# Flamingo block with experts: attention scores kept in PSUM, with mask and maximum put in by matmul

### What is the reference?

```python
q = _split_heads(query @ Wq.T + bq)            # query is the layernorm of x
k = _split_heads(key_in @ Wk.T + bk)           # key_in is ctx_1024
v = _split_heads(value @ Wv.T + bv)            # value is ctx_1024
scores = jnp.einsum('bhqd,bhkd->bhqk', q, k) / jnp.sqrt(jnp.float32(D_K))
scores = jnp.where(pm == 0, jnp.float32(-1000000000.0), scores)
scores = scores + src_mask
p_attn = jax.nn.softmax(scores, axis=-1)
x = jnp.einsum('bhqk,bhkd->bhqd', p_attn, v)
...
x = x + jnp.tanh(g_xattn[0]) * (x_att @ Wo.T + bo)
# then: router over 8 experts, the best two per token, expert FFNs, a shared FFN, layernorm, residual
x = x + jnp.tanh(g_ffn[0]) * _L0_ffn_ref(_layernorm(x, axis=-1), ...)
```

### What was edited?

- Scores stay in PSUM, in pairs of banks (1,024 columns, one for each tile in turn). The query tile holds eight heads in two selections instead of four in four groups, and a score matmul reads 64 rows and writes 64 rows, with 256 columns: eight for a tile, as before, but with 64 rows of input instead of 128.
- The mask is added by four matmuls of 512 columns in fp32r, with the identity as weights (mask split in a high and a low part, half of the heads each). VectorE takes the negated maxima from PSUM and splits them in two parts, and four more such matmuls add them. ScalarE's exp reads PSUM.
- VectorE's mask addition and GpSimd's subtraction go; keep, mask and bias work moves from GpSimd to VectorE, spread over the four steps of a quad with the layernorm and routing steps. GpSimd is left with the scatters, which are all issued in the attention stage.
- The context comes transposed, so its transposes and their copy go. q is written by two activations of 128 rows instead of four of 32. The feeding matmuls share one bank instead of two.
- The order on each engine is another (the output projection is three steps behind, not four), and the loops are written out.

```diff
+    m.pairs = [ctx.enter_context(nc.psum_tensor(f"pair{i}", [P, 1024], F32)) for i in range(4)]
+    m.banks = [m.pairs[i // 2][:, i % 2 * 512:(i % 2 + 1) * 512] for i in range(8)]
...
-        sc_ps, pt_ps = banks[0:2], banks[2:4]
-        fa_ps, fb_ps, att_ps, out_ps = banks[4:8]
+        sc_ps = m.pairs[0:2]
+        pt_ps = banks[4:6]
+        f_ps, ao_ps = banks[6:8]
+        att, tot, proj = (ao_ps[:, i * P:(i + 1) * P] for i in range(3))
+        PRE = 3 * P
 
...
+                sp.dma_start(cT[:, par, :], a["ctx_T"][:, bass.ds(q * QW, QW)]).then_inc(done, 16)
...
-            def scores(n, u, par, q, h):
-                if u == 0 and h == 0:
-                    need(pe, q_ready, q, per=NG, total=NQ)
+            pe.wait_ge(setup_pool, 5)
+
+            def scores(n, u, par, q):
+                if u == 0:
+                    need(pe, q_ready, q, per=2, total=NQ)
                     need(pe, k_ready, q, per=HG, total=NQ)
-                need(pe, masked, n - 1, per=2, k=h + 1)
-                for g in (2 * h, 2 * h + 1):
-                    for b in range(2):
-                        i = pe.matmul(sc_ps[h][b * S:(b + 1) * S, (g % 2) * 256:(g % 2) * 256 + 256],
-                                      qg[:, par, g, u * P + b * S:u * P + (b + 1) * S],
-                                      kbd[:, par, 2 * u + b].rearrange("p j k -> p (j k)"), start=True, stop=True)
-                i.then_inc(scores_done, 1)
+                    need(pe, mask_step, q, per=MASK_STEPS, total=NQ)
+                need(pe, exped, n - 2)
+                ps = sc_ps[u % 2]
+                for s in range(2):
+                    for half in range(2):
+                        rows = slice(64 * half, 64 * half + 64)
+                        at = half * 512 + s * 256
+                        for b in range(2):
+                            pe.matmul(ps[S * b:S * b + S, at:at + 256],
+                                      qg[rows, par, s, u * P + S * b:u * P + S * b + S],
+                                      kbd[rows, par, 2 * u + b].rearrange("p j k -> p (j k)"),
+                                      start=(s == 0), stop=False, skip_group_check=True)
+                for half in range(2):
+                    for part in range(2):
+                        i = pe.matmul(ps[:, half * 512:(half + 1) * 512].rearrange("p (h k) -> p h k", k=S),
+                                      ident_r[:, :].bitcast(F32R), wide_mask(part, par, u),
+                                      start=False, stop=False, skip_group_check=True)
+                i.then_inc(masked, 1)
+
+            def subtract(n, u):
+                need(pe, max_split, n, per=2)
+                ps = sc_ps[u % 2]
+                for half in range(2):
+                    for part in range(2):
+                        top = mx_hl[:, part, u % 2, half * 8:half * 8 + 8].bitcast(F32R)
+                        i = pe.matmul(ps[:, half * 512:(half + 1) * 512].rearrange("p (h k) -> p h k", k=S),
+                                      ident_r[:, :].bitcast(F32R), top.unsqueeze(2).broadcast_to([P, H // 2, S]),
+                                      start=False, stop=(part == 1), skip_group_check=True)
+                i.then_inc(subbed, 1)
 
             def turn(n, u):
...
+            def step(j):
+                for v in range(2 * QT):
+                    par, u = v // QT, v % QT
+                    q = j * 2 + par
+                    n = j * 2 * QT + v
+                    if u == 1 and exists(q - 3, NQ):
+                        need(pe, aT_ready, n - 3)
+                        need(pe, x2_ready, n - 4)
+                        prefix(q - 3)
+                    if exists(n - 3, NT):
+                        project_out(n - 3, (u - 3) % QT)
+                    if exists(n, NT):
+                        scores(n, u, par, q)
+                    feed_a(u, par, q)
+                    if exists(n - 2, NT):
+                        if u == 2:
+                            need(pe, v_ready, q, per=4, total=NQ)
+                        if u == 1 and exists(q - 3, NQ):
+                            need(pe, pref_copied, q - 3, per=2, total=NQ)
+                        values(n - 2, (u - 2) % QT, par if u >= 2 else 1 - par)
+                    if exists(n - 1, NT):
+                        turn(n - 1, (u - 1) % QT)
+                    feed_b(u, j, par, q)
+                    if exists(n, NT):
+                        subtract(n, u)
...
+            def maxima(n, u):
+                need(ve, masked, n)
+                need(ve, subbed, n - 2)
+                ve.tensor_reduce(mx[:, u % 2, :], sc_ps[u % 2][:, :].rearrange("p (h k) -> p h k", k=S),
+                                 X, ALU.max, negate=True).then_inc(maxed, 1)
+
+            def max_high(n, u):
+                need(ve, maxed, n)
+                ve.tensor_copy(mx_hl[:, 0, u % 2, :].bitcast(F32R), mx[:, u % 2, :]).then_inc(max_split, 1)
+
+            def max_low(n, u):
+                need(ve, max_split, n, per=2, k=1)
+                ve.tensor_tensor(mx_hl[:, 1, u % 2, :].bitcast(F32R), mx[:, u % 2, :], mx_hl[:, 0, u % 2, :],
+                                 ALU.subtract).then_inc(max_split, 1)
 
...
-            def add_mask(n, u, par, q, h):
-                if h == 0:
-                    need(ve, turned, n - QT, per=2)
-                    need(ve, mask_ready, q, total=NQ)
-                need(ve, scores_done, n, per=2, k=h + 1)
-                ve.tensor_tensor(prob[:, u, h * 512:(h + 1) * 512].rearrange("p (h k) -> p h k", k=S),
-                                 sc_ps[h][:, :].rearrange("p (h k) -> p h k", k=S),
-                                 mask[:, par, u, :].unsqueeze(1).broadcast_to([P, H // 2, S]),
-                                 ALU.add).then_inc(masked, 1)
-
-            def maxima(n, u):
-                need(ve, masked, n, per=2)
-                ve.tensor_reduce(mx[:, u, :], prob[:, u, :].rearrange("p (h k) -> p h k", k=S),
-                                 X, ALU.max).then_inc(maxed, 1)
...
+            def kept_keys(j, par, q):
+                p2 = quad_loaded(ve, j, par, 1)
+                need(ve, kT_ready, q, total=NQ)
+                ve.tensor_scalar(keep[:, :], pad_k[:, p2, :], 0, 0.0, ALU.is_equal, ALU.is_equal).then_inc(keep_ready, 1)
+
+            def masks(i, j, par, q):
+
+                p2 = 1 - par
+                if i == 0:
+                    quad_loaded(ve, j, par, 1)
+                    need(ve, mask_step, q, per=MASK_STEPS, total=NQ)
+                    ins = ve.tensor_scalar(mask[:, :, :], pad_q[:, p2], 0, NEG, ALU.is_equal, ALU.mult)
+                else:
+                    need(ve, mask_step, q + 1, per=MASK_STEPS, k=i, total=NQ)
+                if i == 1:
+                    ins = ve.tensor_tensor(mask[:, :, :], mask[:, :, :], srcm[:, :].unsqueeze(1).broadcast_to([P, QT, S]),
+                                           ALU.add)
+                elif i == 2:
+                    ins = ve.tensor_copy(mask_hl[:, 0, p2].bitcast(F32R), mask[:, :, :])
+                elif i == 3:
+                    ins = ve.tensor_tensor(mask_hl[:, 1, p2].bitcast(F32R), mask[:, :, :], mask_hl[:, 0, p2],
+                                           ALU.subtract)
+                ins.then_inc(mask_step, 1)
+
+            def add_bias(q):
+                need(ve, xn_ready, q, per=QT, total=NQ)
+                xs = x_all[:, cols_of(q * QT, QT)].rearrange("p (t d) -> p t d", t=QT)
+                ve.tensor_tensor(xs, xs, bo_row[:, :].unsqueeze(1).broadcast_to([P, QT, D]),
+                                 ALU.add).then_inc(xb_ready, 1)
+
+            def norms_and_routes(*which):
+                def run(j, par, q, at):
+                    for kind, i in which:
+                        if kind == "n" and q + at <= NQ + 1:
+                            norms(i, q + at, (par + at) % 2)
+                        if kind == "r" and exists(q + at - 3, NQ):
+                            route_a(i, q + at - 3)
+                return run
+
...
+                        ac.activation(prob[:, (u - 1) % 2, :], sc_ps[(u - 1) % 2][:, :], ACT.Exp).then_inc(exped, 1)
...
+                        for s in range(2):
+                            ac.activation(qg[:, 1 - par, s, :], f_ps[:, :], ACT.Identity, bias=cols[:, 3 + s:4 + s],
+                                          scale=cst[:, C_SEL + s:C_SEL + s + 1]).then_inc(q_ready, 1)
...
-                    if exists(n, NT):
-                        need(po, maxed, n)
-                        ps = prob[:, u, :].rearrange("p (h k) -> p h k", k=S)
-                        po.tensor_tensor(ps, ps, mx[:, u, :].unsqueeze(2).broadcast_to([P, H, S]),
-                                         ALU.subtract).then_inc(subbed, 1)
-                    if u == 0 and exists(q + 1, NQ):
-                        p2 = quad_loaded(po, j, par, 1)
-                        need(po, kT_ready, q, total=NQ, apart=True)
```

(194 more changed lines are left out.)

380 lines of the change are left out of this document (141 added, 239 removed).

### Where does the old version spend its time?

The page is one execution under the profiler, slowest core; times in us unless marked ns, Lnnn a source line. Parts: engine busy times, 40 slices in busy tenths (PEclk is TensorE's granted clock), DMA queues, the critical chain, the costliest instruction groups (busy, mean ns, idle before and its releaser), DMA issues. The chain is left out here.

```text
span 922.1 us, 25499 instructions
## 1 busy us (share of the span) xinstructions
PE 701.0 (76%) x7818; PEld 556.0 (60%) x7819; DVE 725.7 (79%) x2244; ACT 535.4 (58%) x1099; POOL 485.9 (53%) x422
## 2 busy tenths in 40 slices
PE   1879788777877887788787300999999999979880
PEld 1556565455555554555555200989999999966560
DVE  5689989999999899988998570786666666655998
ACT  1777676558656765676554200655656566536983
POOL 6445466675667566756655372355665566550000
PEclk9899999999999999999998655899999999998995
DMA  4311022202221222130001172122222222224642
GB/s 108 74 46 39 30 63 68 55 31 74 66 53 38 66 66 54 34 92 28 16 30 37 47 249 78 48 68 77 72 77 77 75 77 72 77 60 138 182 138 91
DMA packets 90406, 66.22 MB, mean 72 GB/s; under 512 B 17008, under 2 KB 79728, under 8 KB 90352
## 3 DMA queue, kind: packets, MB, share of 16 engines
q1 hardware_dynamic: 69152, 35.49, 15.3%
q0 software_dynamic: 8448, 17.45, 5.8%
q10 hardware_dynamic: 12752, 12.58, 4.1%
HBM read 38.21 MB, written 23.09 MB: 66 GB/s over the span
## 5 line engine op out<-in xcount | busy, mean ns | idle before, releaser
L1193 POOL DMA_INDIRECT expert_results<-y,dest x136 | 144.0, 1059 | 125.2 <-DVE y L1160 104.2
L834 POOL TENSOR_TENSOR prob<-prob,mx 128x1024 f32<-128x1024 f32 x64 | 121.5, 1899 | 150.3 <-DVE mx L536 150.3
L1044 ACT ACTIVATE hT<-bank,b1g_c,gate_c 128x256 f32<-128x256 f32 x272 | 138.6, 563 | 94.4 <-PE bank L76 86.5
L166 POOL DMA_INDIRECT expert_lists<-xn,slots x128 | 126.8, 990 | 58.4 <-issue 30.6
L366 PE MATMUL bank<-kbd,qg 128*64 128x256 f32 x1024 | 135.8, 405 | 4.6 <-DVE prob L529 3.0
L1004 PE MATMUL bank<-w,hT 128*128 x1088 | 134.7, 277 | 0.4 <-ACT hT L1044 0.3
L1004 PEld LDWEIGHTS bank<-w,hT 128*128 128x128 f32 x1088 | 127.1, 192 | 3.0 <-issue 1.9
L762 ACT ACTIVATE PT<-bank 128x512 f32<-128x512 f32 x128 | 69.0, 592 | 74.7 <-PE bank L377 74.6
L383 PE MATMUL bank<-w_att,aT 128*128 128x128 f32 x128 | 32.5, 337 | 93.9 <-DVE aT L522 63.4
L529 DVE TENSOR_TENSOR prob<-bank,mask 128x512 f32<-128x512 f32 x128 | 86.0, 673 | 18.7 <-PE bank L366 18.3
L366 PEld LDWEIGHTS bank<-kbd,qg 128*64 128x64 f32 x1024 | 70.6, 143 | 44.4 <-issue 14.1
(11 more groups left out here) (168 smaller groups left out, 1608.8 us busy)
## 6 DMA issues: line engine op xcount, KB each, us to landing
rows<-expert_lists SPq DMA_DIRECT2D x70, 130.0 KB, 2.2
yin<-expert_results SPq DMA_DIRECT2D x16, 512.0 KB, 5.4
x_all<-in_x SPq DMA_DIRECT2D x16, 256.0 KB, 2.8
ctx_in<-in_ctx SPq DMA_DIRECT2D x16, 256.0 KB, 3.3
pad_k<-in_mask_BxS_ik SPq DMA_DIRECT2D x16, 256.0 KB, 4.0
xn2T<-x2T ACTq DMA_DIRECT2D x16, 256.0 KB, 2.3
out<-res ACTq DMA_DIRECT2D x7, 512.0 KB, 4.7
expert_results<-y,dest POOLq DMA_INDIRECT x136
```

The lines of the kernel that those rows point to most:

```text
L166: po.indirect_dma_start(lists[:, :], bass.IndirectOffsetOnAxis(ap=m.slots[:, par, t, k:k + 1], axis=0), m.xn2[:, par, t, :], None).then_in ...
L834: po.tensor_tensor(ps, ps, mx[:, u, :].unsqueeze(2).broadcast_to([P, H, S]), ALU.subtract).then_inc(subbed, 1)
L1044: ac.activation(hT[:, par, c, :], h_ps[par][c // 2][:, (c % 2) * SL:(c % 2 + 1) * SL], ACT.Gelu, bias=b1g_c[:, c, bass.ds(e, 1)], scale=ga ...
L1193: po.indirect_dma_start(results[:, :], bass.IndirectOffsetOnAxis(ap=dest[:, par, h, :], axis=0), y[:, par, h, :], None).then_inc(sent[par] ...
```

### How long did it take before?

| | before |
|---|---|
| device time, median of 3 | 919.6 us (917.67 to 922.63) |
| the profiled execution: its own time / its span | 924.44 us / 922.1 us |
| busy over the span: PE, DVE, ACT, POOL | 701.0, 725.7, 535.4, 485.9 us |
| experts: PE in 600 to 800 us | 198.24 us busy |
| GpSimd, last instruction of the attention stage | a scatter that ends at 517.1 us |
| GpSimd, the 16 scatters at the start of the experts stage | 530.67 to 552.8 us |
| PE between the stages, 536 to 566 us | 0 us busy |

### What was expected?

The prediction took VectorE to bound the attention stage before and TensorE after. From 919.6 us it took 48 us for shorter steps and 10 us for the scatters, giving 862 us, 8 times in 10 between 815 and 905 us.

### Faster or slower?

The edit saved 7.5% of the run time.

| | before | after |
|---|---|---|
| device time, median of 10 | 919.48 us (915.92 to 924.93) | 851.39 us (850.62 to 852.69) |
| ratio, 95% interval | | 0.9254 (0.9234 to 0.9273) |
| span of the profiled execution | 922.1 us | 850.4 us |
| first taking of maxima to the last (63 steps) | 33.54 to 494.65 us, 7.32 us on average | 30.16 to 429.88 us, 6.34 us on average |
| the first 11 of these steps | to 98.44 us, 5.90 us each | to 95.65 us, 5.95 us each |

The account below looks back on a forecast made before the run.

Parts of the forecast that it names:

- the gain of a step: Attention stage: a step falls to about 6.85 us, 0.75 us less, 48 us over 64 steps.
- VectorE bound the stage before: Attention stage before the change: VectorE sets the pace, busy for 93.4 of 100 us, TensorE for 78.4.
- GpSimd holds VectorE up, about 1.6 us a step: Attention stage: VectorE stalls beside GpSimd, an estimated 1.6 us a step, which go with GpSimd's arithmetic.
- VectorE falls from 7.1 to 5.2 us a step: Attention stage: without two 0.67 us mask additions and the stalls, with about 1.0 us given back, VectorE reaches roughly 5.2 us.
- Scores fall from 2.2 to 1.1 us because four matmuls run side by side: TensorE's score matmuls: 64 input rows let four run side by side instead of two, leaving 1.1 of 2.2 us.
- TensorE becomes the bound at about 6.65 us plus 0.2 us of waits: Attention stage: TensorE needs 6.6 to 6.7 us a step, with 0.2 us of VectorE-TensorE waits about 6.85 us.
- the base of 5.9 us of work a step: TensorE's work in an attention step before the change, 78.4/13.2 = 5.9 us, from which the new step was priced.
- The price of the added matmuls, 0.24 us each: TensorE, attention stage: eight new fp32r matmuls of 512 columns cost 8 x 0.24 = 1.9 us a step.
- A step of 7.6 us over 64 steps, 485 us: Attention stage before the change: thirteen tiles in 100 us give about 7.6 us a step, 64 steps about 485 us.
- The 16 scatters give 10 us: Between the stages: 16 scatters 1.26 us apart leave the experts' start, the last eight still following the last routing; about 10 us.
- The way to the other side, scores that gain nothing from 64 rows: Attention stage: scores stay at 2.2 us, TensorE needs 7.8 us a step, time about 930 us; slower was given 0.06.

### Why was the prediction right?

The time fell from 919.5 to 851.4 us, where 862 us (815 to 905) was forecast. The main cause: GpSimd's arithmetic no longer holds up VectorE, which set the step before. In the kernel before, taking away only GpSimd's subtraction brought 919.7 to 865.9 us, 54 of the 68 us; in the changed kernel, adding such an operation, whose result nobody needs, brought 851.4 to 932.5 us. The bound then passed to TensorE, whose middle step (16th to 48th of 64 tiles) is 6.42 us instead of VectorE's 7.69 us, and the cheaper score matmuls are what makes that step short enough: with the old score matmuls in the changed kernel the time was 920.5 us, no gain at all.

The mechanism held; that the sum came within 11 us is in part luck. It priced the gain of a step too low, at 0.75 us where the middle steps gained 1.27 us, and counted it for all 64 steps, where the first 11 gained nothing (5.90 us each before, 5.95 us after). The two errors pull against each other: the 63 steps gave 61.4 us, 0.97 us on average, where 48 us was forecast.

- **VectorE bound the stage before: held.** It was busy for 93.4 of 100 us. Cheaper score matmuls alone, with loops written out, took TensorE's busy share from 78.4 to 69.7 of 100 us and left the time at 923.4 us.
- **GpSimd holds VectorE up, about 1.6 us a step: held; the size is shown in part.** Beside a 1.90 us subtraction a 32-column operation took 1904 ns and a cast of 8 columns 1690 ns; without the subtraction they took 193 and 162 ns. Taking the subtraction away cut VectorE's work from 7.2 to 5.9 us in a middle step, 1.3 us, with GpSimd's mask, keep and bias work still there; no run took all of GpSimd's arithmetic away and nothing else. The Trainium skill, "SBUF — State Buffer", section "Who interferes with whom", states that VectorE and GpSimd share one pair of ports, taken for a whole instruction, and that a VectorE operation with two SBUF inputs contends with a GpSimd operation that reads SBUF. The traces agree: such operations ended with GpSimd's (249.84 + 1.71 us beside 249.61 + 1.90 us in the changed kernel with the added operation). In that kernel the low part of the maxima, an operation with two SBUF inputs, took 1.70 to 1.77 us in the 44 tiles where it ran beside GpSimd's operation and 0.16 to 0.17 us in the 15 where it did not. The mask additions of the kernel before, with one input in PSUM, took 0.68 us in the mean where they started while GpSimd's arithmetic ran, and 0.67 us otherwise. The same section lists tensor_reduce as never contending on this chip. The maxima, which are such reductions, mostly ended before the subtraction began; the few that ran beside other GpSimd arithmetic took 1.21 us like all others.
- **VectorE falls from 7.1 to 5.2 us a step: held.** It fell from 7.2 to 5.2 us in a middle step.
- **Scores fall from 2.2 to 1.1 us because four matmuls run side by side: held in its size.** The 16 records of a tile's scores lasted 1.95 us before and 1.09 us after. The Trainium skill, "TensorE: Matmul & The Clock Gate", section "Part 3: Packing small matmuls — row/col tiling", says that matmuls in distinct row and column tiles of the array run concurrently. The trace agrees with that in time: with 128 input rows in the changed kernel scores took 1.95 us a tile instead of 1.1 us, and the average step was 1.03 us longer.
- **TensorE becomes the bound at about 6.65 us plus 0.2 us of waits: right engine, too long by 0.4 us.** The middle step was 6.42 us, with TensorE busy for 100 of 100 us, so the 0.2 us of waits did not come. The other part is the base of 5.9 us of work a step: it was read at a granted clock of 0.95, and after the change the clock was 1.00. In the kernel before without the subtraction, where TensorE's instructions are the same and its clock was 1.00, TensorE was busy for 0.834 x 6.72 = 5.6 us a step. The price of the added matmuls, 0.24 us each, was right: they measure 0.23 us from start to start. With 5.6 us as its base and no waits the prediction's sum gives 6.3 us.
- **A step of 7.6 us over 64 steps, 485 us: right for the middle, not for the stage.** Thirteen tiles in 100 us are the middle step of 7.69 us. The first 11 steps took 5.90 us each, so the 63 steps took 461.1 us.
- **The 16 scatters give 10 us: mis-sized.** The experts' first matmul came 16.8 us sooner after its stage began, but the attention stage ran 10.8 us longer after its last tile, a net 6 us. That the last eight must follow the last routing was foreseen, and it makes up the 10.8 us: VectorE ended the last routing at 463.2 us, 33 us after its last maxima (35 us before the change); eight scatters 1.26 us apart followed, to 473.7 us, and the stage ended at 476.0 us, where before it ended right after the routing. What fell short is the other side: the 16 scatters had taken 22.1 us at the experts' start, and only 16.8 us of it came back.
- **The way to the other side, scores that gain nothing from 64 rows: its price was near, its condition false.** It was put at 930 us with a step of 7.8 us, though that step gives 919.6 + 0.2 x 64 - 10 = 922 us by the prediction's own sum. The changed kernel with score matmuls of 128 rows took 920.5 us.
- **Written-out loops, which the prediction did not price,** were worth about 4 us (915.6 beside 919.7 us, ratio 0.9965, interval 0.9933 to 0.9997).

What stays open: how much of the 54 us from dropping the subtraction is due to exp no longer waiting for it, and how much to TensorE's granted clock, which rose from 0.95 to 1.00 in the same run. From 200 to 300 us none of VectorE's idle time before the change was put down to GpSimd or ScalarE, which speaks against a large share of the first, but no run parted them. Whether the scatters could leave the end of the attention stage sooner was not tried.

### What carries over to other kernels?

Before judging an engine's work by its busy time, compare the longest and shortest durations of one and the same small operation: a 32-column operation of 1.9 us beside a GpSimd operation of 1.9 us is a wait written down as work. Multiply a busy share only with the length of a step in the same stretch: the average over the stage was 7.32 us here and the middle step 7.69 us, because the first steps are shorter. When one bound is lifted, price the next one: here the kernel with mask and maxima on TensorE gained nothing until the score matmuls were made cheaper too (920.5 and 851.4 us), and the cheaper score matmuls alone gained nothing either (923.4 us). Work moved to the other side of a stage boundary still has to end before the boundary; count both sides.

### What did the runs show of the hardware that was not expected?

- A held-up operation costs most where another engine waits for it: a GpSimd operation whose result nobody needs, 1.90 us long, made the middle step 1.22 us longer. In three steps of four it stretched an operation of 16 columns from 0.16 to 1.75 us, for which TensorE then waited.
- Relieving an engine that was not the bound went with a lower clock: with the smaller score matmuls alone, TensorE's busy share fell from 81.25 to 69.71 of 100 us and its granted clock from 0.94 to 0.90 in the same stretch, and the time was 923.4 us beside 915.6 us with the larger ones. That the clock made the difference in time was not tested. With TensorE busy throughout, the clock was 1.00, the full 2.4 GHz; it was 1.00 as well with TensorE busy for 83.39 of 100 us, in the kernel before without the subtraction.
